# Four-layer convolution stack: strips of the attention product in turn, the skip term on TensorE, the gate on VectorE

### What does this kernel compute?

```python
# L0: windows of 16 tokens, 6 heads of 16 channels
aw = jax.nn.softmax(scores, axis=-1)
y = jnp.einsum('bnij,bjnh->binh', aw, v).reshape(Bw, L, C)
...
# L1: 3 sequences of 32 channels, 256 inner channels, 16 states
def step(h, inp):
    dt_t, B_t, C_t, x_t = inp
    h = h * jnp.exp(dt_t[..., None] * A) + (dt_t * x_t)[..., None] * B_t[:, None, :]
    return (h, jnp.einsum('nds,ns->nd', h, C_t))
...
y = ys.transpose(1, 0, 2) + xc * D
y = y * jax.nn.silu(z)
return y @ out_proj_W.T
```

### Which lines change?

The attention product now runs all four strips inside the innermost loop, over a quarter of the groups per stage. The term D times xc is no longer added by VectorE: at the start of each unit TensorE multiplies xc by a diagonal matrix of D into the PSUM tile in which the states are then added. VectorE multiplies that PSUM tile by silu(z) in one instruction, and GpSimd's gate is gone. Six small tiles of L3 move into the shared work tile, which makes room for the diagonal matrices.

```diff
-        cT = sb("cT", [C, C])
...
-        gw = sb("gw", [C, C])
+        d_diag = sb("d_diag", [128, DT_T, 128])
...
+        cT, m2T, lg, lg2, at, gw = (at_work(4352 + C * k, C, C) for k in range(6))
...
-                for g in range(GROUPS):
+                for g in range(GROUPS // 4 * j, GROUPS // 4 * (j + 1)):
                     for h in range(HEADS0):
                         blk = ((g % 4) * HEADS0 + h) * 32
-                        ins = nc.tensor.matmul(PA[32 * j:32 * j + 32, 128 * g + DH * h:128 * g + DH * (h + 1)],
-                                               pt[32 * j:32 * j + 32, g // 4, blk:blk + 32],
-                                               vt[32 * j:32 * j + 32, g, DH * h:DH * (h + 1)], start=True, stop=True)
+                        for w in range(0, 128, 32):
+                            ins = nc.tensor.matmul(PA[w:w + 32, 128 * g + DH * h:128 * g + DH * (h + 1)],
+                                                   pt[w:w + 32, g // 4, blk:blk + 32],
+                                                   vt[w:w + 32, g, DH * h:DH * (h + 1)], start=True, stop=True)
                 ins.then_inc(S("l0_pv"), 1)
...
             if s == 0 and n:
-                pe.wait_ge(S("scan_y_left"), n // DS)
+                pe.wait_ge(S("scan_yz"), n // DS)
+                pe.wait_ge(S("prep_xc"), n // DS)
+            if s == 0:
+                for t in range(DT_T):
+                    nc.tensor.matmul(PY[:, t, :], d_diag[:, t, :], xc[:, t, half(hf)], start=True, stop=False)
             for t in range(DT_T):
-                ins = nc.tensor.matmul(PY[:, t, :], ident[:], hs[:, n % NH, t, :], start=(s == 0), stop=(s == DS - 1))
+                ins = nc.tensor.matmul(PY[:, t, :], ident[:], hs[:, n % NH, t, :], start=False, stop=(s == DS - 1))
             ins.then_inc(S("scan_y"), 1)
...
-            for t in range(DT_T):
-                ins = nc.vector.scalar_tensor_tensor(yz[:, t, :], xc[:, t, half(hf)], dcols[:, 1, t:t + 1], PY[:, t, :],
-                                                     ALU.mult, ALU.add)
-            ins.then_inc(S("scan_y_left"), 1)
-
-        def scan_pool_gate(pool, k):
-            pool.wait_ge(S("scan_y_left"), k + 1)
-            nc.gpsimd.tensor_tensor(yz[:], yz[:], sz[:, :, half(k % 2)], ALU.mult).then_inc(S("scan_yz"), 1)
+            nc.vector.tensor_tensor(yz[:], sz[:, :, half(hf)], PY[:], ALU.mult).then_inc(S("scan_yz"), 1)
...
-                if unit_end(n, GATE_LAG) is not None:
-                    scan_pool_gate(pool, unit_end(n, GATE_LAG))
```

More of the change, by code:

```diff
@@ L234, in conv_stack_kernel @@
             (w_conv[:], a["w_in"]), (w_tap, a["w_tap"]), (w_z[:], a["w_z"]), (w_bcr[:], a["w_bcr"]),
-            (w_dt[C:C + DT_RANK, :], a["w_dt"]), (dcols[:], a["dcols"]), (a_log[:], a["a_log"]),
+            (w_dt[C:C + DT_RANK, :], a["w_dt"]), (dcols[:], a["dcols"]), (d_diag[:], a["d_diag"]), (a_log[:], a["a_log"]),
             (sel_f[:], a["sel"]), (w_out[:], a["w_out"]), (w_proj1[:], a["w_proj1"]), (w_inv[:], a["w_inv"]),
@@ L1445, in layout @@
         "ident": np.eye(128),
+        "d_diag": np.stack([np.diag(d) for d in l1["D"].reshape(DT_T, 128)], 1),
         "center": np.eye(C) - 1.0 / C,
```

### What does the profiler show before the change?

The page is one execution under the profiler, slowest core; times in us unless marked ns, Lnnn a source line. Parts: engine busy times, 40 slices in busy tenths (PEclk is TensorE's granted clock), DMA queues, the critical chain, the costliest instruction groups (busy, mean ns, idle before and its releaser), DMA issues. The chain is left out here.

```text
span 17449.9 us, 148892 instructions
## 1 busy us (share of the span) xinstructions
PE 13544.6 (78%) x45110; PEld 5743.3 (33%) x45110; DVE 13762.1 (79%) x16228; ACT 9153.4 (52%) x14169; POOL 10810.3 (62%) x6179
## 2 busy tenths in 40 slices
PE   6777787777787777887777877778877778777786
PEld 3333333333333333333333333333333333333332
DVE  4888877888877888778877788887788777888875
ACT  4555555555555555555555555555555555555553
POOL 3666655666656666556666566665566665666655
PEclk8888888888888888888888888888888888888887
DMA  1121111212111211112121112111121211121111
GB/s 51 61 68 64 65 62 57 69 63 69 63 61 61 69 63 63 63 57 69 63 68 62 61 61 68 64 63 63 59 68 64 68 62 61 62 67 64 63 64 47
DMA packets 393264, 1100.01 MB, mean 63 GB/s; under 512 B 59507, under 2 KB 116597, under 8 KB 392231
## 3 DMA queue, kind: packets, MB, share of 16 engines
q1 hardware_dynamic: 392361, 1089.18, 19.2%
HBM read 930.35 MB, written 46.33 MB: 56 GB/s over the span
## 5 line engine op out<-in xcount | busy, mean ns | idle before, releaser
L813 POOL TENSOR_TENSOR hs<-hs,cc 128x1024 f32<-128x1024 f32 x3072 | 7285.0, 2372 | 3359.1 <-DVE hs L800 3234.3
L760 PE MATMUL PY<-hs,ident 128*128 128x512 f32 x12288 | 7072.1, 706 | 623.5 <-POOL hs L813 518.5
L777 ACT ACTIVATE da<-dt,neg_a 128x512 f32<-128x512 f32 x6144 | 4198.8, 715 | 5281.2 <-DVE hs L800 4431.4
L760 PEld LDWEIGHTS PY<-hs,ident 128*128 128x128 f32 x12288 | 2649.5, 222 | 3593.1 <-issue 2547.7
L787 DVE TENSOR_TENSOR PD<-u,PBB 128x512 f32<-128x512 f32 x3072 | 2125.9, 692 | 1128.1 <-PE PBB L750 952.7
L750 PE MATMUL PBB<-bc_s,sel 96*128 96x512 bf16 x3072 | 1305.5, 427 | 1665.3 <-DVE hs L800 1456.2
L788 DVE TENSOR_TENSOR PBB<-u,PBB 128x512 f32<-128x512 f32 x3072 | 2113.4, 688 | 0.0
L809 POOL COPY carry<-hs 128x2 f32<-128x2 f32 x1536 | 339.0, 221 | 2798.6 <-DVE hs L800 2798.6
L800 DVE TENSOR_TENSOR_SCAN hs<-da,carry,PD 128x512 f32<-128x512 f32 x1536 | 1955.3, 1273 | 2.9
L800 DVE TENSOR_TENSOR_SCAN hs<-da,carry,PBB 128x512 f32<-128x512 f32 x1536 | 1924.8, 1253 | 0.0
L800 DVE TENSOR_TENSOR_SCAN hs<-da,PD 128x512 f32<-128x512 f32 x1536 | 1860.3, 1211 | 3.7 <-ACT da L777 0.7
(11 more groups left out here) (214 smaller groups left out, 16652.8 us busy)
## 6 DMA issues: line engine op xcount, KB each, us to landing
cc<-c_rows SPq DMA_DIRECT2D x1536, 512.0 KB, 3.7
work<-f_rows SPq DMA_DIRECT2D x396, 256.0 KB, 4.0
work<-xp SPq DMA_DIRECT2D x396, 54.0 KB, 1.9
f_rows<-work SPq DMA_DIRECT2D x33, 416.0 KB
st<-xn SPq DMA_DIRECT2D x99, 128.0 KB, 2.4
x_back<-x_kept SPq DMA_DIRECT2D x33, 384.0 KB, 4.4
f_rows<-work SPq DMA_DIRECT2D x33, 384.0 KB
sq<-zc SPq DMA_DIRECT2D x396, 32.0 KB, 1.9
```

Source lines behind the costliest of these rows:

```text
L760: ins = nc.tensor.matmul(PY[:, t, :], ident[:], hs[:, n % NH, t, :], start=(s == 0), stop=(s == DS - 1))
L777: nc.scalar.activation(da[:, n % NS, t, :], dt[:, t, half(hf)], ACT.Exp, scale=neg_a[:, t, s:s + 1]) \
L813: nc.gpsimd.tensor_tensor(hs[:, n % NH], hs[:, n % NH], cc[:, q % NC, n % PER].unsqueeze(1).broadcast_to([128, DT_T, HALF]), ALU.mult).the ...
```

### What were the times without the change?

| What | Value |
|---|---|
| Measured, median of 3 | 17449.07 us (17426.14 to 17457.33) |
| Profiled execution | 17451.69 us, span 17449.9 us |
| PE (TensorE) busy | 13544.6 us, 78% |
| DVE (VectorE) busy | 13762.1 us, 79% |
| ACT (ScalarE) busy | 9153.4 us, 52% |
| POOL (GpSimd) busy | 10810.3 us, 62% |
| Mean granted clock of TensorE | 0.857 |

### Did it help?

The kernel now needs 3.5% less time.

The changed kernel takes 16835.56 us (median of 3, 16833.91 to 16838.17), against 17449.07 us before: 613 us less, a ratio of 0.9651 with a 95% interval of 0.9629 to 0.9673.

A forecast was written before the change was run, and what follows sets the result against it. The prediction took the loop over 32 images as bound by VectorE's scan work, with TensorE just behind. It summed 25 + 170 + 125 = 320 us off 17449 us to 17130 us, range 16950 to 17360 us.

The forecast's parts named there:

- the 125 us for the strips in turn: Probabilities times V: four corners working at once shorten a stretch where VectorE waits for TensorE; 125 us booked.
- if the pace falls to some 30 ns: Probabilities times V: matmul pace down from 42 to 55 ns each, saving 5 to 6 us of TensorE an image.
- Skip term and gate: Scan units: one product from PSUM replaces VectorE's skip pair, 25 us; gate off GpSimd, 170 us of VectorE's 351.1 us wait.
- The diagonal's cost: Scan units: diagonal matmuls add 1.9 us of TensorE to each of 192 units, about 360 us.
- The slower side, 17550 us,: Diagonal matmuls delay broadcast rows, strips gain nothing, little gate wait returns: about 17550 us; chance of over 0.2% slower 0.08.

### Why was the prediction right in direction and too small?

The forecast was 17130 us, in 16950 to 17360 us; measured were 16835.56 us. The direction and the places were right, and one term of the sum, the 125 us for the strips in turn, was too small by a factor of three. That VectorE's work and waits are the end's time held: its waits fell by 593 us and its busy time by 23 us, against 613 us of the kernel.

- **The main cause: the four strips in turn, 405 of the 613 us.** With this part alone the kernel took 17057.7 us against 17462.4 us. The small matmuls of the probabilities times V (12,672 records, two for each fp32 matmul of the program) kept TensorE busy for 566.6 us before and for 160.6 us with the strips in turn, 406 us less. A burst of 96 took 3.21 to 5.30 us before and took 0.99 to 1.48 us after. One still takes some 192 ns, but the next starts after 12.7 ns by the mean and not after 44.7 ns, so some fifteen overlap where some four did. The Trainium skill's page "TensorEngine Tiling (Array Packing)", section "Key Properties", says that different tiles can load weights and multiply in parallel. The traces agree with it, and they show that here the order had to be by turns: with the same matmuls in the same four stages, but twelve matmuls of the program to a strip before the next, bursts took 2.91 to 4.74 us and the kernel 17173.07 us.
- **The step that failed: "if the pace falls to some 30 ns", booked as 125 us.** The mechanism was named (four corners, which are 32-by-32 parts of the array, at once), but its pace was guessed and not worked out. A quarter of the 42 to 55 ns between matmuls would have been 10 to 14 ns, and 10 to 15 ns were measured (0.99 to 1.48 us by 96). The 42 to 55 ns also left out the fast bursts: at a granted clock of 0.99 one of 3.21 us already started a matmul each 33 ns with no change at all, and with the strips in turn it was 10 ns at 1.00. At 0.50 it was 55 ns before and 15 ns after. So the strips saved 12.3 us of TensorE in each of the 33 rounds, and not 5 to 6 us. The trace of before did not say whether a corner or the issue of instructions set that pace; the run with the strips in turn did.
- **How much of that TensorE time counts: about all of it.** The prediction booked 125 us of the 165 to 198 us that its own 5 to 6 us make over the rounds. Measured were 405 us of the kernel for 406 us of this group. The wait of VectorE at the softmax scaling fell from 331.1 to 68.5 us, and the wait for the broadcast rows that queue behind the bursts gave 147 us more. That the two numbers are so close is in part chance, since TensorE's other matmuls took 80 us less as well, at a slightly higher mean clock (0.867 against 0.857).
- **Skip term and gate: about right, in size and in kind.** The prediction booked 195 us: 25 for VectorE's shorter work, and 170 of its wait for the output projection, the rest of which the diagonal matmuls would take. With skip and gate changed and the strips as before, the kernel took 17229.26 us, 233 us less. VectorE's busy time fell by 26 us. The wait for the projection fell from 351.1 to 66.1 us, 285 us, while others grew, so that all waits together fell by 202 us.
- **The gate's move alone pays nothing.** With only the gate moved to VectorE the kernel took 17563.13 us, 112 us more than before: the wait for the projection fell to 66.1 us there too, but VectorE was 277 us busier and only 165 us of waits went. Moving the skip term as well makes room for the gate. The two together cost VectorE one instruction of 1.22 us that reads PSUM; with only the gate moved it spends 1.40 us on the skip term and 1.49 us by the mean on the gate. From there, taking the skip term off VectorE saved 303 us of its busy time and about 340 us of the kernel.
- **The diagonal's cost.** Booked were 360 us of TensorE, about half of which would be lost again at the end. The group took 407.7 us. A second copy of these matmuls added 343 us to the group and 211 us to the kernel, so a price of half or more was right for added work. What the first copy cost the kernel, no run shows by itself. From gate alone to gate and skip together TensorE's busy time grew by only 87 us (13698.9 to 13785.8), since its other matmuls took less: the group that adds the states up went from 7143.2 to 6995.4 us, and the mean granted clock from 0.854 to 0.865. Whether the clock rose because of the diagonal matmuls, or because VectorE keeps TensorE waiting less, no run separates.
- **The slower side, 17550 us,** did not come. It wanted strips that gain nothing, and they gained 405 us; and little of the gate's wait coming back, and 285 us of it came. Its third condition, that most of the diagonal's TensorE time reaches the end, held for a second copy (211 of 343 us), but skip and gate together still gained 233 us.

Open: the skip term moved to TensorE with the gate left on GpSimd was not run, so its value is known only behind the gate's move. A sum by parts (112 more, 340 less, 405 less) makes 633 us, against 613 us measured, and holds for this order of steps.

### What carries over to other kernels?

Count the small matmuls of a kernel by the corner of the array that they use. If many in a row use the same one and others are free, put them in turn, one instruction each. As a first price divide the pace by the number of corners, taking the pace at the granted clock of that burst (here four corners gave a factor of 3.2 to 3.6), then ask who waits for that stretch.

A wait that an engine ends by taking over the work is worth only the difference: add the busy time to the ledger of the engine that sets the end, and look for a form in which the extra work falls together with one that is there already, as here the gate with the read of PSUM.

### What did the runs show of the hardware?

- Small fp32 matmuls (32 by 32 weights, 16 columns) in one corner of the array started each 33 ns in a burst of 3.21 us (granted clock 0.99, the level of 2.4 GHz) and each 55 ns in one of 5.30 us (0.50, the level of 1.2 GHz); over four corners in turn each 10 ns in a burst of 0.99 us (1.00) and each 15 ns in one of 1.48 us (0.50). The mean time of one stayed at 192 to 194 ns. With twenty-four records to a corner before the next it was 30 ns (2.91 us, 1.00) and 49 ns (4.74 us, 0.50).
- The gate with both operands in SBUF took 1225 ns at the median, but 2356 ns at most and 1486 ns by the mean; with one operand in PSUM it was 1210 to 1223 ns throughout (median 1220). The page "GPSIMD Engine Reference" of the Trainium skill, section "1. Specifications", says that GpSimd's SBUF interface is shared with VectorE and contended by VectorE instructions with two SBUF inputs. The two spreads agree with that, though no run here took GpSimd away to show it. Over the run the form with both operands in SBUF took 51 us more (285.4 less 233.9 us).
- The output projection's matmuls took 767 ns by the mean in the kernel before, where TensorE waits for GpSimd's gate, and 598 ns in the changed kernel: of the 485.1 us of this group 120 us were gone, with the same instructions. The difference is the granted clock. At 8035 us, behind a wait of 4.65 us, four of them took 3.60 us at a granted clock of 0.53; at 8322 us, behind one of 1.31 us, 1.90 us at 1.00. Of the 94 whole bursts of four behind long waits (3.92 to 4.66 us) 92 were slowed, to 2.42 us or more; all 96 behind short ones (at most 1.42 us) took 1.90 or 1.91 us. With only the gate moved the group took 381.5 us. So ending TensorE's wait for GpSimd also gave these matmuls back their clock, which the prediction had not priced.

The timeline of the kernel before shows the last point in two units, and the view of its stretch under each (length, PE busy, granted clock, DMA share, GB/s):

```profile
8322.31 1.90 PE L768 MATMUL PB<-dtw,w_out 128*32 128x512 f32 x4 [1.31 <-POOL dtw L831]
```

```profile
8322.31:8324.21 1.90, 1.90 (x5) 1.00 0.00 0
```

```profile
8035.69 3.60 PE L768 MATMUL PB<-dtw,w_out 128*32 128x512 f32 x4 [4.65 <-POOL dtw L831]
```

```profile
8035.69:8039.29 3.60, 3.60 (x5) 0.53 0.04 9
```
